# Last expert stage of a four-stage mixer: products, norms, sums and copies in another order and on other engines

**Profile.** The page is one execution under the profiler, slowest core; times in us unless marked ns, Lnnn a source line. Parts: engine busy times, 40 slices in busy tenths (PEclk is TensorE's granted clock), DMA queues, the critical chain, the costliest instruction groups (busy, mean ns, idle before and its releaser), DMA issues.

```text
span 300.7 us, 4937 instructions
## 1 busy us (share of the span) xinstructions
PE 274.3 (91%) x1742; PEld 136.8 (46%) x1742; DVE 227.5 (76%) x624; ACT 154.1 (51%) x337; POOL 121.6 (40%) x79
## 2 busy tenths in 40 slices
PE   7999999999999997989999999999989979699792
PEld 2433222222223441255556878555556545456461
DVE  3328999999999999867759765466854475796955
ACT  2156665556356443817665885857313655234250
POOL 4002999999999977533002454000110000102002
PEclk9999999999999999999999999999969999999998
DMA  5894000000000000050000000000000000000000
GB/s 159 286 378 175 0 0 1 2 1 0 2 1 0 2 0 0 2 209 1 2 0 1 3 2 0 2 1 2 0 0 2 1 3 0 0 2 0 10 2 9
DMA packets 5290, 9.50 MB, mean 32 GB/s; under 512 B 2721, under 2 KB 3425, under 8 KB 5010
## 3 DMA queue, kind: packets, MB, share of 16 engines
q1 hardware_dynamic: 5266, 9.19, 8.8%
HBM read 9.06 MB, written 0.13 MB: 31 GB/s over the span
## 4 chain that ended last, share of the span: by engine, by line
PE 52%; DVE 31%; issue 9%; ACT 4%; POOL 3%; DMA 1%; DVEq 0%; POOLq 0%
DVE arena L1355 12%; PE ps L912 6%; PE ps L897 6%; DVE arena L1342 4%; DVE x L1470 4%; PE ps L786 3%; PE ps L1162 3%; PE ps L712 3%; PE ps L828 2%; PE ps L1065 2%; PE ps L834 2%; PE ps L1050 2%; PE ps L927 2%; PE ps L675 2%; PE ps L1132 2%
## 5 line engine op out<-in xcount | busy, mean ns | idle before, releaser
L430 POOL TENSOR_TENSOR arena<-arena 128x1024 f32<-128x1024 f32 x31 | 72.5, 2355 | 13.2 <-DVE arena L1355 13.1
L1355 DVE TENSOR_TENSOR_SCAN arena<-ps,arena 128x1024 f32<-128x1024 f32 x32 | 72.5, 2281 | 0.4 <-ACT ps L518 0.4
L518 ACT ACTIVATE ps<-ps,aneg 128x510 f32<-128x510 f32 x64 | 39.5, 656 | 28.6 <-PE ps L786 28.4
L396 POOL TENSOR_TENSOR rstd<-ve,mhalf 128x2 f32<-128x2 f32 (+1 forms) x14 | 10.6, 755 | 107.5 <-DVE ve L1265 99.7
L786 PE MATMUL ps<-arena 32*128 32x510 f32 x128 | 36.5, 635 | 3.5 <-DVE arena L1342 2.8
L544 ACT ACTIVATE arena<-ps,cols 128x256 f32<-128x256 f32 x64 | 25.5, 473 | 14.3 <-PE ps L899 13.7
L1342 DVE TENSOR_TENSOR arena<-ps,arena 128x1024 f32<-128x1024 f32 x26 | 31.1, 1201 | 0.7 <-PE ps L792 0.7
L792 PE MATMUL ps<-arena 32*128 32x512 f32 x104 | 29.1, 635 | 0.0
L834 PE MATMUL ps<-idle 128*128 128x512 bf16 x93 | 25.3, 382 | 0.0
L1470 DVE SCALAR_TENSOR_TENSOR x<-ps,ww,x 128x64 f32<-128x64 f32 x86 | 17.9, 277 | 7.6 <-PE ps L927 7.5
L1162 PE MATMUL ps<-xt,arena 64*128 64x256 f32 x64 | 16.8, 394 | 3.8 <-DVE arena L1677 3.8
(11 more groups left out here) (198 smaller groups left out, 535.6 us busy)
## 6 DMA issues: line engine op xcount, KB each, us to landing
arena<-in_w SPq DMA_DIRECT2D x5, 512.0 KB, 5.4
bias<-in_rpb SPq DMA_DIRECT2D x1, 1408.0 KB, 8.6
w<-in_w SPq DMA_DIRECT2D x2, 512.0 KB, 6.3
arena<-in_w SPq DMA_DIRECT2D x1, 1024.0 KB, 11.0
arena<-in_w_conv SPq DMA_DIRECT2D x1, 576.0 KB, 3.6
w_bc<-in_w_bc SPq DMA_DIRECT2D x1, 512.0 KB, 6.5
c<-in_c SPq DMA_DIRECT2D x1, 336.0 KB, 5.7
arena<-in_spread SPq DMA_DIRECT2D x1, 256.0 KB, 6.6
```

Source lines behind the costliest of these rows:

```text
L430: pool.tensor_tensor(hc[:, i % HC_SLOTS], states[i % STATE_SLOTS], c_all, ALU.mult).then_inc(hc_done, 1)
L518: act.activation(a, a, ACT.Exp, scale=aneg[:, q:q + 1]).then_inc(exp_done, 1)
L1355: dve.tensor_tensor_scan(h, decay_banks(i).rearrange("p s l -> p (s l)"), h, 0.0, ALU.mult, ALU.add).then_inc(scan_done, 1)
```

**Starting point.**

- median of three runs: 301.25 us (299.77, 301.25, 302.66)
- the profiled execution: its own time, and the span of its instructions: 302.46 us, 300.7 us
- mean granted TensorE clock of the profiled execution: 0.985
- busy in the span: TensorE 274.3 us (91%), VectorE 227.5 (76%), ScalarE 154.1 (51%), GpSimd 121.6 (40%)
- the chain that ended last, by engine: TensorE 52%, VectorE 31%, issue 9%, ScalarE 4%, GpSimd 3%

**Computes.**

```
# end of the third expert block
y = jnp.nan_to_num(y, nan=0.0, posinf=10000.0, neginf=-10000.0);  t = t + y
# last mixing block
x = x + einsum('bhwc,co->bhwo', layernorm(x), W)
# fourth expert block: 16 experts, the two best of each token
logits = einsum('bsd,de->bse', xn, gate_w) + gate_b
top_probs, top_idx = top_k(softmax(logits), 2);  top_probs /= sum(top_probs)
dispatch = sum(one_hot(top_idx) * top_probs)
hidden = silu(einsum('bsd,edh->bseh', xn, w1)) * einsum('bsd,edh->bseh', xn, w2)
out = x + einsum('bseo,bse->bso', einsum('bseh,eho->bseo', hidden, w3), dispatch)
```

**Modification.**

- VectorE's order: the first two gate products of image one stand around `finish(1)`, the following ones between the norm, the router's steps and the residual sum; `norm(7, 1)` stands before round 5, `router_second(3, 0)` and `router_weights(3, 0)` behind it. The first two rounds of image two stand ahead of `fours_added(0)` and `combine_four(0, 2)`, the next ones one place earlier each.
- The two copies `turned(6)` and `turned(7)` of image two move from VectorE to ScalarE (`second_turned`): behind SiLU 4 and behind the third output copy of image one.
- TensorE's order: `turn(6, 1)` moves from before round 3 to behind round 4, `project(1)` from before round 4 to behind round 5, and `down_four(im, 0)` keeps its place behind round 3. The five products of zeros behind image one are left out.
- Four 2 of image two: VectorE weighs it by one `weighted_four` in place of eight multiply-and-add instructions, and GpSimd adds it up in two further sums of 128 x 256. `combine_four(1, 3)` now opens the residual, and `fours_added_last` waits for six sums of GpSimd in place of four.

```diff
--- before.py
+++ after.py
@@ -464,6 +464,12 @@
             add_fours(0)
             add_fours(1)
 
+            v, w = (four[q].rearrange("p (t e c) -> p t e c", t=TPI, e=4) for q in (0, 2))
+            pool.wait_ge(comb, 24)
+            pool.tensor_tensor(w[:, :, 0:2], w[:, :, 0:2], w[:, :, 2:4], ALU.add).then_inc(acc_ready, 1)
+            pool.wait_ge(acc_ready, 5)
+            pool.tensor_tensor(v[:, :, 0:2], v[:, :, 0:2], w[:, :, 0:2], ALU.add).then_inc(acc_ready, 1)
+
 
         @block.scalar
         def _(act):
@@ -474,6 +480,12 @@
                 m = P if n % 2 else CH
                 act.wait_ge(xt_ps[0], n + 1)
                 act.activation(xt[0:m, 0:HALF], turn_bank(n, 0)[0:m, 0:HALF], ACT.Copy).then_inc(xt_sb[0], 1)
+
+            def second_turned(n):
+
+                m = P if n % 2 else CH
+                act.wait_ge(xt_ps[1], n + 1)
+                act.activation(xt[0:m, HALF:], turn_bank(n, 1)[0:m, 0:HALF], ACT.Copy).then_inc(xt_sb[1], 1)
 
             act.preload_act_table(ACT.Exp)
             turned(0)
@@ -652,9 +664,13 @@
                     act.activation(gate[:, j % 2], bank(1 + 2 * (j % 2)), ACT.Silu).then_inc(gate_ready, 1)
                     if j == (1 if im else 3):
                         second_gate(3, im)
+                    if im == 0 and j == 4:
+                        second_turned(6)
                     if j in (5, 7):
                         output_copy(im, (j - 5) // 2)
                 output_copy(im, 2)
+                if im == 0:
+                    second_turned(7)
                 output_copy(im, 3)
 
             gates(0)
@@ -1198,14 +1214,14 @@
                     pe.wait_ge(comb, 18)
                     logits_of(3, 0)
                 gates(im, 2)
+                gates(im, 3)
+                down_four(im, 0)
+                gates(im, 4)
                 if im == 0:
                     turn(6, 1)
-                gates(im, 3)
-                down_four(im, 0)
+                gates(im, 5)
                 if im == 0:
                     project(1)
-                gates(im, 4)
-                gates(im, 5)
                 down_four(im, 1)
                 four_turned(im, 0)
                 gates(im, 6)
@@ -1224,8 +1240,6 @@
                 if im == 0:
                     gates(1, 1)
                 four_turned(im, 3)
-                if im == 0:
-                    keep_warm(5, 5)
 
 
         @block.vector
@@ -1669,7 +1683,6 @@
             experts(2, 0)
             finish(0)
             experts(2, 1)
-            finish(1)
 
             def gate_mul(im, j):
                 base = 96 + 8 * im
@@ -1712,48 +1725,48 @@
                 n = LN_OF_FFN[3]
                 tt = slice(TPI, 2 * TPI)
                 v = four[0].rearrange("p (t e c) -> p t e c", t=TPI, e=4)
-                dve.wait_ge(acc_ready, 4)
                 dve.wait_ge(last_four, 1)
+                dve.wait_ge(acc_ready, 6)
                 link(dve.tensor_tensor(x[:, n + 1, tt], x[:, n + 1, tt], v[:, :, 0], ALU.add))
                 dve.tensor_tensor(x[:, n + 1, tt], x[:, n + 1, tt], v[:, :, 1], ALU.add).then_inc(resid, 1)
 
+            gate_mul(0, 0)
+            finish(1)
+            gate_mul(0, 1)
             norm(6, 1)
-            gate_mul(0, 0)
+            gate_mul(0, 2)
             normed_rows(6, 1)
-            gate_mul(0, 1)
+            gate_mul(0, 3)
             router_top(3, 0)
-            gate_mul(0, 2)
-            turned(6)
-            router_second(3, 0)
-            gate_mul(0, 3)
+            gate_mul(0, 4)
             add(6, 1, bank(0), proj_ps, 4)
             norm(7, 1)
+            gate_mul(0, 5)
+            router_second(3, 0)
+            normed_rows(7, 1)
             router_weights(3, 0)
-            gate_mul(0, 4)
-            gate_mul(0, 5)
-            normed_rows(7, 1)
             weighted_four(0, 0)
             gate_mul(0, 6)
             gate_mul(0, 7)
             weighted_four(0, 1)
-            turned(7)
             router_top(3, 1)
+            gate_mul(1, 0)
             fours_added(0)
+            gate_mul(1, 1)
             combine_four(0, 2, False)
-            gate_mul(1, 0)
+            gate_mul(1, 2)
             combine_four(0, 3, False)
-            gate_mul(1, 1)
+            gate_mul(1, 3)
             router_second(3, 1)
-            gate_mul(1, 2)
+            gate_mul(1, 4)
             router_weights(3, 1)
-            for j in range(3, 6):
-                gate_mul(1, j)
+            gate_mul(1, 5)
             weighted_four(1, 0)
             gate_mul(1, 6)
             gate_mul(1, 7)
             weighted_four(1, 1)
-            combine_four(1, 2, True)
-            combine_four(1, 3, False)
+            weighted_four(1, 2)
+            combine_four(1, 3, True)
             fours_added_last()
 
 
```

**Effect.** Faster: a run takes 1.5% less time than it did.

| | before | after |
|---|---|---|
| median, beside each other on one chip | 301.96 us (4 runs, 299.77 to 302.77) | 298.14 us (4 runs, 296.58 to 298.27) |
| profiled execution: its time, and its span | 302.46, 300.7 us | 298.27, 296.5 us |
| first gate product on TensorE, at | 257.59 us | 256.53 us |
| first of the last additions on VectorE, at | 297.96 us | 293.76 us |
| the stage, between these two | 40.37 us | 37.23 us |

After to before is 0.985 (95% interval 0.980 to 0.989): 1.5% faster, 3.8 us by the medians. The forecast of 299.0 was near the time, in part by luck: it starts from 301.25, the median of three runs, while the medians of the kernel before in the later comparisons are 302.4 to 302.6. The gain was sized at 2.3 us, and "within 1%" held 0.72 of the chances where the case that came, faster by over 1%, held 0.25.

What follows compares the result with a forecast made beforehand. Waits passing between VectorE and TensorE, then VectorE and the store, were taken as the bound. Image one 0.1, image two 1.9 and the end 0.3 summed to 2.3 us: 301.25 - 2.3 = 299.0 us, range 297.4 to 300.9.

Steps and rivals of the forecast that it cites:

- within 1%: Outcome class for the whole kernel: a time of 298.2 to 304.3 us, given a chance of 0.72.
- Image one: First part of the stage: gains 0.1 us, as TensorE's 1.9 us idle time turns into a wait behind ScalarE's tanh.
- 0.74, some 1.0 for the four's products and 0.73 for the logits: Path from product 7 of image one, at 273.45, to image two's router logits, put at 275.95 us.
- The tanh: On ScalarE in image one: it stands ahead of SiLU 4 and makes VectorE wait 1.0 us before product 4.
- The rival that had image one gain too: Tanh doesn't hold SiLU 4, so VectorE passes on 1.0 to 1.1 us: gain 3.4, time 297.9; chance 0.17.
- The stretched row: VectorE, image two's router: one row beside GpSimd's sums takes 0.64 us in place of 0.19, so 0.45 is kept.
- Image two: Second part of the stage: earlier gate products on VectorE gain 1.9 us; TensorE's round 5 let go at 284.4.
- The end: Four 2 weighed by one multiplication, with two more GpSimd sums: gains 0.3 us, GpSimd last by 0.4.
- the rival of held sums: At the end, GpSimd's sums hold VectorE's additions of four 3: gain only 0.65, time 300.6 us; chance 0.11.
- The clock: Rival: TensorE's clock falls in image two's gap at 283; a 5.9 us fall costs 2.8, giving 301.7; chance 0.10.
- each shorter than the 1.91 at 262.05, after which the same pitch went on: New TensorE idle times at about 261, 266.5, 274 and 283, 0.4 to 1.2 us each, against the old one.

Runs made afterwards that it cites:

- four_waits: The changed kernel with the fourth four of image one waiting for both of its gate products before its first product: stage 37.72 us, ratio to before 0.989.
- tanh_late: The changed kernel with ScalarE's tanh of image one put two rounds later, behind the first output copy: stage 36.52 us, ratio to before 0.986.
- one_only: The kernel before with only image one's part of the change; image two, end and products of zeros as before: stage 39.32 us, ratio 0.996.
- before_again: The unchanged kernel before, run against itself: stage 41.50 us, ratio 1.001.
- before_mix_warm: The kernel before with five products of zeros added at the involution block ahead of the stage: stage 42.90 us, ratio to before 0.997.
- two_only: The kernel before with only image two's new order of products, without the products of zeros behind image one: stage 38.42 us, ratio 0.987.
- end_only: The kernel before with only the new end, four 2 weighed by one multiplication and two more GpSimd sums: stage 39.92 us, ratio 0.999.
- gap_warm: The kernel before with seven products of zeros added in TensorE's 1.91 us idle time of image one: stage 41.97 us, ratio 1.001.
- warm_back: The changed kernel with the five products of zeros behind image one put back: stage 37.83 us, ratio to before 0.991.

**Why the prediction was right and wrong.**

*Image one: mis-sized.* The step that failed is "0.74, some 1.0 for the four's products and 0.73 for the logits", with which the sum went from product 7 to the router's logits. Product 7 itself was well placed, at 273.45; in the trace after it starts 0.60 behind 271.62, so at 272.22, or 273.28 with the 1.06 by which this stage starts earlier. But from there to the router it took 2.03 and not 2.5, because the four's first products begin behind product 6 and run beside product 7. four_waits takes that overlap away and the stage gets 0.48 longer. With product 7's 0.17 this is all but 0.02 of the 0.66 by which image one was mis-sized. I had taken a wait for the whole four, where the code has one for each of its two rounds.

*The tanh: right.* SiLU 4 waits for it as forecast (a wait of VectorE of 0.76, where 1.0 was put), and tanh_late shows that its place costs 0.72 of the stage. The rival that had image one gain too gave a time of 297.9, near the one measured, but by a tanh that holds nothing; its mechanism didn't happen.

*The stretched row: kept at 0.45 too much, and it was 0.20.* It took 0.39 for 0.19. It is another row now, because the router's steps fall at another place beside GpSimd's sums; in tanh_late it is a third one, at 0.77. Among the parts this 0.25 shows in one_only alone; in the kernel after, a wait of 0.21 for a SiLU takes its place.

*Image two: right.* 1.95 for 1.9. Round 5 starts at 282.54, 283.60 with the 1.06, against 284.4 in the sum; the 0.8 is image one's 0.76. A gap of 1.00 stands ahead of it, where 1.2 was put.

*The end: right, 0.43 for 0.3.* GpSimd's chain took 3.66 from its first sum to the last additions (3.78 in the sum), and is last by 0.45. The multiply-and-adds beside the sums kept their pitch, six in 1.23. So the rival of held sums fell. They read PSUM and one tensor in SBUF, and the row that did stretch (L1424, 0.39) reads two in SBUF. The section "Who interferes with whom" of the Trainium skill's page "SBUF — State Buffer" says that a VectorE instruction with two SBUF inputs contends with a GpSimd instruction that reads SBUF, and one with a single SBUF input doesn't. These rows agree with it, but two SBUF inputs don't always cost VectorE time: L1418 has two as well, starts at 274.93 beside a sum that starts at 274.92, and keeps its 0.19, while that sum takes 0.79 where the others of its size at the end take 0.72 or 0.73.

*The clock: the mechanism was right, for the wrong kernel.* The step that failed is that of the idle times "each shorter than the 1.91 at 262.05, after which the same pitch went on". With it the sum put the clock of the kernel before at nothing. That was one execution. before_again and before_mix_warm show the same 1.91 us followed, or broken into, by 1.2 GHz, for 3.4 and 6.8 us, at a price of 1.1 and 2.5 us of the stage. Five traces with the old order of image one have this idle time (the two of before, two_only, end_only, before_mix_warm), and two of them a fall at it; gap_warm, where it is filled, falls later in the stage; of eleven traces with the new order of image one none falls in the stage before TensorE's products end. And the zeros that were left out weren't what held the clock (warm_back). So beyond the 3.14 of the order the change takes away an idle time behind which the clock may fall. The page "TensorE: Matmul & The Clock Gate" of the Trainium skill, Part 1, has the gate follow how busy TensorE has been of late. The traces agree in so far as the falls in the stage stand at thin places (TensorE busy for 1.36 of 3 us in before_mix_warm, 1.29 of 3 in gap_warm); they also show the same idle time without a fall. In my forecast I held the rule against leaving out the zeros and not against the kernel before.

*The sum.* 3.14 of order; the rest of what the times show (3.8 to 4.7 between the medians, by the pair) is put down to the clock. The executions with the highest mean granted clock show the order without it: in the comparisons above nine of the kernel before with 0.997 took 299.64 to 299.79, and the two shortest of the kernel after, with 0.999 and 0.996, took 296.58 and 296.59, so 3.1 to 3.2 less. That the clock falls in the stage is shown where there is a trace; for an execution without one the mean granted clock says that it fell, but not where. The falls at 220, ahead of the change, come in both kernels, for 3.4 or 6.7 us where no zeros were put there; the 1.06 ahead of the stage in the first pair of traces is therefore not counted as the change's.

*Open.* one_only holds three edits of image one together (VectorE's order, the two copies on ScalarE, TensorE's order), and no run takes them apart. gap_warm moved the fall without changing the time, so the price of the fall in the median was not measured by taking it away from the old kernel alone. Why the same idle time is followed by a fall in one execution and not in another, no run here says.

**What to carry to other kernels.**

When a list is laid out anew, follow each wait to the instruction that holds it: a block whose first half needs only the first of two products starts a product earlier than a sum by blocks says. Look in every in-order list for the small instruction that waits for another engine, here a tanh of 0.20 us that held a SiLU and a copy; moving it two rounds later was worth 0.7 us more of the stage. And one profiled execution does not show that an idle time is harmless to the clock: look for the same place in several traces before it goes into a sum.

**What the runs showed of the hardware.**

- An idle time of 1.91 us of TensorE was followed by full clock in three traces (before, two_only, end_only); in two others 3.4 (before_again) or 6.8 us (before_mix_warm) at 1.2 GHz came behind it or began in it. In before_again the products had started again at 260.88, and the clock fell between 262 and 263 (1.00 in 261 to 262, 0.68 in 262 to 263).
- In gap_warm products of zeros filled one thin place, at 261, and the clock fell at the next one, 20 us later.
- Which row of VectorE stretches beside GpSimd's sums, and to what (0.38 to 0.77 for 0.19), differs with where it falls beside them: in the traces shown it is one of three instructions of the same router, and one other with two SBUF inputs beside a sum (L1418) kept its 0.19.
